# Perceiver attention with an expert layer behind it: where the softmax denominators are summed and who reads them

**Profile.** How to read it: one execution, slowest core, us unless ns; L and a number is a source line. 1 busy time by engine, 2 the same in 40 slices (tenths; PEclk the granted TensorE clock), 3 DMA queues, 4 the chain that set the end, 5 groups by cost and what they waited for, 6 DMA issues and landing times.

```text
span 978.1 us, 13155 instructions
## 1 busy us (share of the span) xinstructions
PE 803.9 (82%) x4114; PEld 560.1 (57%) x4114; DVE 701.0 (72%) x1885; ACT 449.2 (46%) x896; POOL 316.5 (32%) x343
## 2 busy tenths in 40 slices
PE   4999999799979996869995878999966517999990
PEld 2654674277427643747773455667654516888870
DVE  5689877987797678564554745667687977777776
ACT  2377356535643574333332335353622305676760
POOL 2000010020002002275553583333341455676740
PEclk9899999999999999788997889999997657999995
DMA  7000000000000000427994710000000412564718
GB/s 257 22 1 22 22 1 22 22 22 1 22 1 1 10 13 0 172 120 219 297 251 108 246 54 12 1 21 2 22 1 0 167 49 60 185 225 161 250 59 268
DMA packets 47795, 82.89 MB, mean 85 GB/s; under 512 B 5648, under 2 KB 36368, under 8 KB 47472
## 3 DMA queue, kind: packets, MB, share of 16 engines
q1 hardware_dynamic: 39664, 60.15, 18.0%
q0 software_dynamic: 7632, 20.85, 7.4%
q10 hardware_dynamic: 432, 1.05, 0.3%
HBM read 60.14 MB, written 21.89 MB: 84 GB/s over the span
## 4 chain that ended last, share of the span: by engine, by line
PE 45%; DVE 31%; ACT 9%; issue 5%; POOL 4%; DMA 4%; DVEq 0%; SPq 0%; ACTq 0%; POOLq 0%
DVE psums L1750 6%; PE ring_psum L569 4%; PE ring_psum L554 4%; PE acc_psum L613 3%; PE ring_psum L601 3%; PE ring_psum L784 2%; PE ring_psum L846 2%; PE ring_psum L865 2%; PE ring_psum L796 2%; PE acc_psum L784 2%; ACT probs L1328 2%; PE ring_psum L984 2%; PE ring_psum L1006 2%; PE ring_psum L640 2%; DMA xg<-l_rows,source 1%
## 5 line engine op out<-in xcount | busy, mean ns | idle before, releaser
L1750 DVE TENSOR_TENSOR psums<-psums,probs 128x1024 f32<-128x1024 f32 x88 | 107.7, 1224 | 23.6 <-ACT probs L1328 15.0
L1328 ACT ACTIVATE probs<-ring_psum,mbias,rkey 128x512 f32<-128x512 f32 x128 | 89.2, 781 | 26.3 <-PE ring_psum L601 19.5
L613 PE MATMUL acc_psum<-probs,vals 128*64 128x512 f32 x384 | 93.8, 610 | 0.0
L1160 POOL TENSOR_SCALAR rowhot<-iota,rrow 128x128 f16<-128x128 f32 x24 | 14.0, 604 | 190.8 <-DVE rtile L1828 130.4
L1256 POOL DMA_INDIRECT y_choices<-y,y_to x40 | 42.8, 1070 | 46.2 <-DVE y L2293 37.0
L1184 POOL DMA_INDIRECT xg<-h_rows,source x47 | 44.5, 947 | 37.1 <-PE ring_psum L776 33.2
L601 PE MATMUL ring_psum<-qhi,khi 64*128 64x512 f32 x192 | 44.7, 455 | 12.7 <-ACT probs L1328 5.1
L1328 ACT ACTIVATE probs<-ring_psum,lbias,rkey 128x512 f32<-128x512 f32 x64 | 44.8, 780 | 17.3 <-PE ring_psum L601 14.4
L1243 POOL DMA_INDIRECT xg<-l_rows,source x40 | 47.5, 1187 | 14.9 <-issue 9.1
L984 PE MATMUL ring_psum<-eT_parts,w_parts 128*128 128x320 f32 x288 | 48.5, 323 | 3.6 <-issue 2.3
L846 PE MATMUL ring_psum<-ctx_t,uT 128*128 128x512 f32 x100 | 48.5, 623 | 2.8 <-ACT uT L1418 1.6
(11 more groups left out here) (396 smaller groups left out, 2053.4 us busy)
## 6 DMA issues: line engine op xcount, KB each, us to landing
w<-in_w SPq DMA_DIRECT2D x32, 512.0 KB, 7.3
y_rows<-ysb SPq DMA_DIRECT2D x47, 128.0 KB, 3.9
ctx_in<-in_ctx SPq DMA_DIRECT2D x8, 512.0 KB, 3.9
e_gu<-in_e_gu SPq DMA_DIRECT2D x1, 4096.0 KB, 13.8
ctx_t<-in_ctxT SPq DMA_DIRECT2D x8, 512.0 KB, 5.4
ctx_n<-in_ctx SPq DMA_DIRECT2D x8, 512.0 KB, 5.7
y_choices<-zeros SPq DMA_DIRECT2D x1, 4096.0 KB, 15.7
y_both<-y_choices SPq DMA_DIRECT2D x16, 256.0 KB, 5.9
```

The lines of the kernel that those rows point to most:

```text
L613: last = pe.matmul(acc_psum[h * DH0:(h + 1) * DH0, m % 2, :], vals[:, j, (2 * p + h) * DH0:(2 * p + h + 1) * DH0], probs[:, n % NPROB, h, ...
L1328: act.activation(probs[:, n % NPROB, h, :], ring.bank(key), ACT.Exp, bias=lbias[:, :] if j < TB else mbias[:, b, j - TB:j - TB + 1], scale ...
L1750: dve.tensor_tensor(dst, dst, src, ALU.add).then_inc(psums_added, 1)
```

**Old kernel.**

- time, median of 3 runs (lowest, highest): 974.25 us (973.56, 977.5)
- the profiled execution: time, span: 979.82 us, 978.1 us
- mean granted clock of TensorE: 0.913 of full speed
- busy share TensorE / VectorE / ScalarE / GpSimd: 82% / 72% / 46% / 32%
- VectorE add of a step to `psums`, L1750: 88 of 1224 ns
- VectorE copy of a pair's first step, L1748: 8 of 690 ns
- VectorE reciprocal of the denominators, L1756, 128x512: 3.36 us
- ScalarE exponential, L1328, 128x512: 192 of about 781 ns
- 20 to 380 us of the span: TensorE busy / VectorE busy / ScalarE busy: 332.78 / 288.40 / 193.97 of 360 us

**Task.**

```python
xn, ln = layernorm(ctx), layernorm(layernorm(x))          # 1024 and 512 rows per batch
q = ln @ W_q; k, v = split(concat([xn @ W_kv, ln @ W_kv]))
sim  = einsum('bhid,bhjd->bhij', rmsnorm(q) * 64**-0.5, rmsnorm(k))
attn = softmax(where(mask, sim, -max))                    # over 1536 keys
x    = x + einsum('bhij,bhjd->bhid', attn, v) @ W_out + b_out
x    = x + shared_mlp(layernorm(x)) + routed_top2_of_16(layernorm(x))
x    = x + attention_over_batch(layernorm(x), ctx, ctx)   # second layer
x    = x + sequence_attention_and_capacity_experts(x)     # second layer
```

**Change tried.** The number of adds that VectorE makes is 12 for the first pair of a batch and 10 for the second; the exponentials of the second pair's last two tiles go to TensorE directly, as further terms of the same sum over partitions. ScalarE copies the denominators out of PSUM into a new tile `den`, and VectorE's reciprocal reads that, except for the last pair of all, which is taken from PSUM in two halves, with each half of the out projection waiting for its own. The denominators of the first pair are summed two tiles earlier (j = 2 for 4), the router's `choose` stands one tile earlier, ScalarE's copies of the turned expert norm one tile later, and its exponential for the router one tile later. On VectorE the key norms are grouped 1 + 2, with the first ahead of `query_low`, where they were 2 + 1.

```diff
@@ -40,6 +40,7 @@
 GATHER_AHEAD = 2
 NXG1 = GATHER_AHEAD * RT1
 NPROB = 4
+SUMMED_DVE = (KT0, KT0 - 2)
 NYG = 4
 NT_DVE = 11
 EPS = 1e-5
@@ -229,6 +230,7 @@
         qsq = nc.alloc_sbuf_tensor_at("qsq", [P, TB, D], F32, offset=probs_at + (NPROB - 1) * 2 * S * 4)
         psums = place(at, "psums", [P, 2, 2 * S])
         rden = place(at, "rden", [P, S])
+        den = place(at, "den", [P, S])
         attnT = place(at, "attnT", [P, NPAIR, S])
         ctx_in = place(at, "ctx_in", [P, 2, TB, D])
 
@@ -436,6 +438,10 @@
         def step(b, p, j):
             return (b * NPAIR + p) * KT0 + j
 
+        def sums_added(b, p, j):
+
+            return b * sum(SUMMED_DVE) + sum(SUMMED_DVE[:p]) + j + 1
+
         def tile_of(n):
 
             return n % B * TB + n // B
@@ -624,17 +630,21 @@
 
             def denominators(b, p):
                 m = b * NPAIR + p
-                pe.wait_ge(psums_added, KT0 * (m + 1))
                 bank = ring.take(pe, ("den", b, p))
+                for j in range(SUMMED_DVE[p], KT0):
+                    for h in range(2):
+                        pe.matmul(bank[h * DH0:(h + 1) * DH0, :], ones[:, 0:DH0], probs[:, step(b, p, j) % NPROB, h, :],
+                                  start=(j == SUMMED_DVE[p]), stop=False, skip_group_check=True)
+                pe.wait_ge(psums_added, sums_added(b, p, SUMMED_DVE[p] - 1))
                 for h in range(2):
                     last = pe.matmul(bank[h * DH0:(h + 1) * DH0, :], ones[:, 0:DH0], psums[:, m % 2, h * S:(h + 1) * S],
-                                     start=True, stop=True, skip_group_check=True)
+                                     start=(SUMMED_DVE[p] == KT0), stop=True, skip_group_check=True)
                 last.then_inc(unit_done, 1)
 
             def out_projection(b):
                 for i in range(2):
                     bank = ring.take(pe, ("wo", b, i))
-                    pe.wait_ge(attn_evacuated, NPAIR * (b + 1))
+                    pe.wait_ge(attn_evacuated, NPAIR * (b + 1) + (i if b == B - 1 else 0))
                     for t in range(2):
                         for p in range(NPAIR):
                             last = pe.matmul(bank[:, t * D:(t + 1) * D], attnT[:, p, (2 * i + t) * P:(2 * i + t + 1) * P],
@@ -728,7 +738,7 @@
                             expert_norm_transposes(b - 1)
                         if j == 8 and p == 0 and b:
                             router(b - 1)
-                        if j == 4 and p == 1:
+                        if j == 2 and p == 1:
                             denominators(b, 0)
                         if j == 10 and p == 1 and b:
                             ranks(b - 1)
@@ -1315,11 +1325,27 @@
                     ring.wait_done(act, ("qT", b, p))
                     act.activation(qhi[:, p, :], ring.bank(("qT", b, p)), ACT.Copy, scale=gqk[:, :]).then_inc(qhi_ready, 1)
 
+            def wait_summed(n):
+
+                m, j = divmod(n, KT0)
+                b, p = divmod(m, NPAIR)
+                if j < SUMMED_DVE[p]:
+                    act.wait_ge(psums_added, sums_added(b, p, j))
+                else:
+                    ring.wait_done(act, ("den", b, p))
+
+            def take_denominators(b, p):
+
+                m = b * NPAIR + p
+                if m:
+                    act.wait_ge(attn_evacuated, m)
+                copies(("den", b, p), den[:, :])
+
             def exps(b, p, j):
                 n = step(b, p, j)
                 if n >= NPROB:
                     act.wait_ge(pv_done, n - NPROB + 1)
-                    act.wait_ge(psums_added, n - NPROB + 1)
+                    wait_summed(n - NPROB)
                 if p == 0 and j % TB == 0:
                     act.wait_ge(rkey_ready, 3 * b + j // TB + 1)
                 for h in range(2):
@@ -1379,11 +1405,14 @@
                 for p in range(NPAIR):
                     for j in range(KT0):
                         exps(b, p, j)
-                        if j == 6 and p == 0 and b:
+                        if j == 7 and p == 0 and b:
                             expert_norm_turned(b - 1)
-                        if j == 8 and p == 0 and b:
+                        if j == 9 and p == 0 and b:
                             router_exp(b - 1)
+                        if j == 3 and p == 1:
+                            take_denominators(b, 0)
                 if b + 1 < B:
+                    take_denominators(b, 1)
                     evac_turned(g + 4)
                     keys(g + 3)
             for i in range(6):
@@ -1741,7 +1770,7 @@
                     if m >= 2:
                         ring.wait_done(dve, ("den",) + divmod(m - 2, NPAIR))
                 else:
-                    dve.wait_ge(psums_added, n)
+                    dve.wait_ge(psums_added, sums_added(b, p, j - 1))
                 src = probs[:, n % NPROB, :, :].rearrange("p h q -> p (h q)")
                 dst = psums[:, m % 2, :]
                 if j == 0:
@@ -1751,10 +1780,23 @@
 
             def normalize_attention(b, p):
                 key, m = ("den", b, p), b * NPAIR + p
-                ring.wait_done(dve, key)
-                dve.wait_ge(attn_evacuated, m) if m else None
-                dve.reciprocal(rden[:, :], ring.bank(key)).then_inc(ring.evacuated(key), 1)
+                if m:
+                    dve.wait_ge(attn_evacuated, m)
+                if m == B * NPAIR - 1:
+                    ring.wait_done(dve, key)
+                    dve.wait_ge(pv_done, KT0 * (m + 1))
+                    for i in range(2):
+                        half = slice(i * S // 2, (i + 1) * S // 2)
+                        ins = dve.reciprocal(rden[:, half], ring.bank(key)[:, half])
+                        if i == 0:
+                            link(ins)
+                        else:
+                            ins.then_inc(ring.evacuated(key), 1)
+                            ring.wait_evacuated(dve, key)
+                        dve.tensor_tensor(attnT[:, p, half], acc_psum[:, m % 2, half], rden[:, half], ALU.mult).then_inc(attn_evacuated, 1)
+                    return
                 ring.wait_evacuated(dve, key)
+                link(dve.reciprocal(rden[:, :], den[:, :]))
                 dve.wait_ge(pv_done, KT0 * (m + 1))
                 if b and p == 0:
                     ring.wait_done(dve, ("wo", b - 1, 1))
@@ -1853,26 +1895,27 @@
                 evac_turned(g + 2)
                 key_sums(g)
                 key_low(g + 1)
+                key_norms(g, 1)
                 query_low(b)
                 key_sums(g + 1)
                 if b + 1 < B:
                     normalize(g + 3)
                 key_low(g + 2)
-                key_norms(g, 2)
                 if b + 1 < B:
                     evac_turned(g + 3)
                 key_sums(g + 2)
-                key_norms(g + 2, 1)
+                key_norms(g + 1, 2)
                 for p in range(NPAIR):
                     for j in range(KT0):
-                        add_probs(b, p, j)
+                        if j < SUMMED_DVE[p]:
+                            add_probs(b, p, j)
                         if j == 1 and p == 0 and b:
                             normalize(("h", b - 1))
                         if j == 10 and p == 0 and b + 1 < B:
                             normalize(g + 4)
                         if j == 4 and p == 1:
                             normalize_attention(b, 0)
-                        if j == 7 and p == 1 and b:
+                        if j == 6 and p == 1 and b:
                             choose(b - 1)
                         if j == 11 and p == 1 and b:
                             place_choices(b - 1)
```

**Predicted.** TensorE, busy 332.78 of 360 us, was taken to bound the first attention. Waits removed, 22 us, less 7.5 us of added matmuls were put at 14.7 us, counted as 12: 962 us, range 953 to 971.

**Outcome.** Change in run time: -1.4%.

The changed kernel took 961.87 us, median of 4 runs (957.78 to 963.05), beside 974.67 us for the kernel before (4 runs, 973.56 to 977.5): a ratio of 0.986, 95% interval 0.9828 to 0.9891. The profiled executions, 963.05 and 979.82 us, lie 16.8 us apart, the medians 12.8; the traces therefore overstate the gain by some 4 us, and are used here to find it, not to size it. One execution of one experiment's kernel (the one without ScalarE's copy) took 1104.65 us at a mean granted clock of 0.72, where its other three had 0.923 to 0.925; it is left out of that kernel's median and ratio.

What follows compares the result with a forecast made beforehand.

Steps and rivals of the forecast that it cites:

- the last adds: First attention, four places: TensorE's 10.6 us wait for VectorE's final adds; fewer adds and new matmuls cover about 9.5.
- The added matmuls: First attention: four more 512-column f32 matmuls per batch, eight passes, add 1.87 us each batch, 7.5 us in all.
- The waits taken away: First attention: TensorE's waits on VectorE, ScalarE or GpSimd that the change removes, 22 us of 30.9.
- the turned rows: First key norms move to where VectorE idled 2.86 us, bringing the turned rows' transfer forward: saves 2 of 2.6 us.
- the exponentials around the turned norm: First attention: putting the exponential ahead of ScalarE's turned norm saves 2 of 5.1 us of TensorE's wait.
- The ranks: First attention: router choices come one add earlier, so about 3.7 of TensorE's 5.5 us wait before the ranks goes.
- the reciprocal: First pair's denominators two tiles earlier, copied by ScalarE, spare 3 of 4.7 us of waits ending on VectorE's reciprocal.
- The step to fear: In-order ScalarE: copies waiting for denominators hold up exponentials, some 2 us at each of seven; about 985 us.
- GpSimd's one-hot rows: Last pair: rows start two adds earlier, which with the halved reciprocal takes 2 of 2.4 us of TensorE's wait.
- The discount from 14.7 to 12: Net saving of 14.7 us counted as 12, because a wait removed partly shows the next.

**Why the prediction was right, and which of its terms were not.**

The forecast was 962 us, and the kernel took 961.87 (974.67 before). The mechanism, TensorE's waits for VectorE and ScalarE less the matmuls added to it, was right. That the sum landed so close is in part luck: it left out new waits of 4.1 us on one side and 5.2 us of clock on the other, and these offset each other.

**The main cause.** In the first attention TensorE has the least slack, and it stood idle for the other engines: for VectorE's last adds of each second pair (10.6 us), for its reciprocal, its router choices and its turned rows, and for exponentials that stood behind ScalarE's copies of the turned norm. In the traced executions TensorE's idle time in the four attention stretches (each batch from its first scores to its out projection) fell from 31.2 to 13.9 us, and these stretches hold 15.6 of the 16.8 us between the two traces. Two parts of the change supply the gain, and about equally: with the two tiles summed on TensorE as the only change the kernel took 965.26 us beside 976.0 (ratio 0.9914, 0.9879 to 0.9948), with the key norms and the turned norm reordered as the only change 966.83 beside 976.0 (0.9909, 0.9887 to 0.9932). In the traces their savings of idle time add up: 10.6 and 6.9 us alone, 17.3 in the whole change. In the times, the two ratios multiply to 0.9824; the whole change gave 0.986 (0.9828 to 0.9891), and the changed kernel without ScalarE's copy, with the first pair's denominators at their old place, 0.9823 (0.9788 to 0.9858). So no run shows that the two halves take away the same lag. With all adds given back to VectorE in the changed kernel, the time was 967.66 us (0.9897, 0.9868 to 0.9926) and the wait for the last adds 9.7 us.

**The added matmuls** were priced at 1.87 us a batch from the value product, 7.5 in all; they took 1.72, 6.9 in all. Right.

**The waits taken away** were summed to 22 us; 17.0 went (30.9 to 13.9 us). The waits that the sum named fell by 21.1 us, and two that it did not name, 4.1 us, came in their place. Term by term: the last adds, forecast 9.5, gave 10.6 (by the forecast's own terms each place had 4.3 us to cover a wait of at most 3.1); the turned rows, forecast 2, gave 2.6; the exponentials around the turned norm, forecast 2, gave 2.8 (5.1 to 2.3). What did not come out:

- The ranks, forecast 3.7 of 5.5 us, gave 0.7 (5.5 to 4.8), and the reciprocal, forecast 3, gave 4.7. These were counted as two savings and are one. The router's choices stand behind the reciprocal on VectorE, so when TensorE no longer stopped at the PSUM bank that the reciprocal was reading, it stopped at the matmuls that rank those choices. With the first pair's denominators summed later and read from PSUM again, the wait on the reciprocal was 4.8 us, that for the ranks 1.4, and the time 958.67 us, not above the whole change's.
- The step to fear was named as ScalarE's copy holding up the exponentials. Nothing came near the 985 us given for it, which does not follow from its own terms either: with the waits unchanged, seven copies of 2 us and 7.5 us of matmuls on 974.25 make 996. But neither does the copy pay: it lengthens the way to the out projection, which waits 1.7 us for its operand in three batches (0 before). That wait is there in the runs that have both the copy and the two tiles on TensorE, and in no other.
- GpSimd's one-hot rows, forecast 2 of 2.4 us, gave nothing: TensorE waits 2.7 us there. The rows started 16.8 us earlier in the span (368.49 for 385.27 us), and TensorE's matmuls ahead of the wait ended earlier by about as much, 17.1 us (370.90 for 387.96).

The other new wait comes with the router's choices in their new place. With `choose` ahead of the add of tile 7, the exponential that takes over that tile's buffer starts late, and the value products wait 2.4 us in three batches. In the second batch the add starts at 182.90 us, behind the choices, and takes 1.22; ScalarE, idle for 4.04 us, starts the exponential at 184.21. The wait is there in every run with `choose` in its new place (2.2 to 2.4 us) and in none with it in its old one; `choose` was not put back by itself.

**The clock was missing from the sum.** A wait can cost more than its length, because TensorE may run at the lower of its two levels, 1.2 for 2.4 GHz, behind it: in the kernel before, the four passes that sum `psums` took 1.08 us behind a wait of 1.21 us and 1.93 behind one of 3.14. In the second and third stretch the granted clock was 0.95 before, and 1.00 and 0.97 after, and TensorE's busy time in the four stretches rose by 1.7 us instead of by the 6.9 of the added work: 5.2 us that the forecast did not count. The granted clocks give an estimate of the same size: the share of full speed that is missing, times the length of the stretch, comes to 8.2 us before and 1.8 after, waits included. The Trainium skill says in "TensorE: Matmul & The Clock Gate", section "Part 1: The HAM clock gate", that the throttled state is the default and that activity releases it; the trace is in line with that: 0.95 in the second and third stretch before, with waits of up to 3.1 us, and 1.00 in the first, where the longest was 1.5 us. Net of all, 17.0 - 6.9 + 5.2 is 15.3 us of the 15.6 in the traced stretches, where 14.7 had been summed and 12 counted. As the 5.2 are a remainder of the busy time, this closes the account and does not test it. The discount from 14.7 to 12 happened to meet the 12.8 us between the medians.

**What stays open.** How the reorderings' share divides is not resolved. With the later turned norm put back the kernel took 963.51 us, ratio 0.9861 for 0.986; its wait is real (5.7 us for 2.3), but it is worth less than the spread of the runs. With the key norms put back it took 965.89 us, ratio 0.9893 (0.9859 to 0.9927), which overlaps the whole change's interval too. Nor is it resolved whether the copy costs time: the kernel without it has the lower ratio, the intervals overlap, and TensorE's idle time is the same. The two halves of the last reciprocal and the earlier `choose` were not tried by themselves. The 1.5 us ahead of the first scores belong to a slower key projection in one trace (6.71 us for eight passes before, 5.17 after); in the six other traces the first scores start at 52.8 to 55.0 us, and the kernel without the copy is the one at 55.0.

**What to carry to other kernels.**

Price a wait of TensorE by its length and by the clock of the matmuls behind it; and before adding up several waits of one engine, ask which of them end on the same late engine, because taking away the first only brings it sooner to the next. When another engine lags at the end of each stage, compare two remedies: less work for it (here two of its adds moved to TensorE) and an earlier start for it (here a small norm put where it stood idle, and other work of ScalarE put behind an exponential). Each was worth 0.9% alone, and their savings of idle time added up.

**What the runs showed of the hardware that was not expected.**

The clock does not fall behind every wait. In the changed kernel the second and the third batch have the same waits (1.85 and 0.79, 1.86 and 0.79 us), and only in the third is the granted clock below 1.00, at 0.97. TensorE in the second batch, where value products (L619) and added sums (L636) alternate (start us, us, idle before):

```profile
183.01 0.20 PE L677 MATMUL ring_psum<-chosen,before 128*128 128x64 f16 x1 [1.85 <-DVE earlier L1844]
...
185.04 1.31 PE L619 MATMUL acc_psum<-probs,vals 128*64 128x512 f32 x3 [0.79 <-ACT probs L1354]
...
186.38 1.69 PE L636 MATMUL ring_psum<-probs,ones 128*64 128x512 f32 x6
```

and in the third:

```profile
273.10 0.20 PE L677 MATMUL ring_psum<-chosen,before 128*128 128x64 f16 x1 [1.86 <-DVE earlier L1844]
...
275.13 2.64 PE L619 MATMUL acc_psum<-probs,vals 128*64 128x512 f32 x4 [0.79 <-ACT probs L1354]
276.89 3.02 PE L636 MATMUL ring_psum<-probs,ones 128*64 128x512 f32 x8
```

The eight passes of the added sums took 3.02 us there and 1.89 in the first batch, ahead of which TensorE had not waited. Executions of one kernel differ in clock as well: with all adds on VectorE they lay between 965.29 and 973.01 us, the longest at a mean granted clock of 0.910, the others at 0.915 to 0.921. The clock is not all of it: the shortest had 0.917.

The reciprocal of 128x512 costs the same from either memory: at the median 3347 ns out of SBUF, where ScalarE had copied the denominators, and 3356 ns out of PSUM. The copy (0.60 us on ScalarE) therefore buys no faster reciprocal, only an earlier release of the PSUM bank.
